# Where ScalarE stores the convolution's result among the rows of a softmax

**Trace summary.** How to read it: one execution, slowest core, us unless ns; L and a number is a source line. 1 busy time by engine, 2 the same in 40 slices (tenths; PEclk the granted TensorE clock), 3 DMA queues, 4 the chain that set the end, 5 groups by cost and what they waited for, 6 DMA issues and landing times.

```text
span 1821.7 us, 28651 instructions
## 1 busy us (share of the span) xinstructions
PE 1722.1 (95%) x7898; PEld 783.9 (43%) x7898; DVE 1255.0 (69%) x2940; ACT 910.0 (50%) x1771; POOL 993.3 (55%) x874
## 2 busy tenths in 40 slices
PE   7798999999999999999999999999999999999996
PEld 3344444444444444444444444444444444444442
DVE  4777676777776777767677767677777677776653
ACT  2345555445555544554544555544555554555532
POOL 3345655556655556555556555555665555655532
PEclk8999999999999999999999999999999999999998
DMA  6235344444334445434444434444434444544333
GB/s 189 63 75 109 81 103 104 102 108 117 86 94 104 103 101 121 95 86 104 103 101 115 106 81 103 104 101 109 116 85 95 104 101 103 122 90 87 85 72 90
DMA packets 537060, 183.16 MB, mean 101 GB/s; under 512 B 494656, under 2 KB 511552, under 8 KB 537024
## 3 DMA queue, kind: packets, MB, share of 16 engines
q1 hardware_dynamic: 532928, 174.34, 40.8%
q0 software_dynamic: 4096, 8.40, 2.0%
HBM read 23.21 MB, written 41.94 MB: 36 GB/s over the span
## 4 chain that ended last, share of the span: by engine, by line
PE 36%; ACT 21%; DVE 17%; issue 15%; SPq 1%; ACTq 1%; DVEq 0%; DMA 0%
PE mm L515 9%; PE mm L513 9%; PE mm L514 9%; ACT w_sb L791 5%; ACT n L778 4%; PE mm L580 4%; PE mm L581 3%; DVE s_max L1030 3%; DVE xe L935 3%; ACT v_hi L807 2%; ACT n_hi L785 2%; ACT w_sb L813 2%; ACT rstd L759 2%; ACT n_hi L798 1%; DVE ch_sum L966 1%
## 5 line engine op out<-in xcount | busy, mean ns | idle before, releaser
L422 POOL TENSOR_TENSOR n_lo<-n,n_hi 128x512 f16<-128x512 f32 x128 | 145.7, 1161 | 237.5 <-ACT n_hi L785 237.5
L429 POOL TENSOR_TENSOR w_sb<-w_sb 128x512 f16<-128x512 f32 x128 | 151.3, 1182 | 165.0 <-ACT w_sb L820 165.0
L436 POOL TENSOR_TENSOR n_lo<-w_sb,n_hi 128x512 f16<-128x512 f32 x128 | 148.4, 1159 | 147.0 <-ACT n_hi L798 147.0
L580 PE MATMUL mm<-tern,n2t_hi 128*128 128x512 f16 x512 | 195.6, 382 | 14.1 <-DMA n2t_lo<-n_lo 14.1
L513 PE MATMUL mm<-vo_hi,nt_hi 128*128 128x512 f16 x512 | 194.8, 380 | 3.3 <-DVE q_lo L1016 3.3
L581 PE MATMUL mm<-tern,n2t_lo 128*128 128x512 f16 x512 | 195.6, 382 | 0.0
L813 ACT ACTIVATE w_sb<-mm,s_bias 128x512 f32<-128x512 f32 x128 | 87.4, 683 | 215.8 <-DVE s_bias L1035 215.8
L513 PE MATMUL mm<-v_hi,pt_hi 128*128 128x512 f16 x512 | 194.1, 379 | 0.9 <-DVE res L1074 0.9
L515 PE MATMUL mm<-vo_hi,nt_lo 128*128 128x512 f16 x512 | 194.8, 380 | 0.0
L514 PE MATMUL mm<-vo_lo,nt_hi 128*128 128x512 f16 x512 | 194.6, 380 | 0.0
L513 PE MATMUL mm<-nt_hi,m_hi 128*128 128x512 f16 x512 | 194.6, 380 | 0.0
(11 more groups left out here) (129 smaller groups left out, 3418.1 us busy)
## 6 DMA issues: line engine op xcount, KB each, us to landing
out_h<-res SPq DMA_DIRECT2D x64, 256.0 KB, 2.3
out_h<-w_sb SPq DMA_DIRECT2D x64, 256.0 KB, 2.3
x_turn<-x_blk SPq DMA_DIRECT2D x32, 256.0 KB, 2.6
x_t<-x_turn SPq DMA_DIRECT2D x128, 64.0 KB, 2.0
w_sb<-in_w_qkv SPq DMA_DIRECT2D x8, 256.0 KB, 4.6
gathered_sb<-in_emb,idx POOLq DMA_INDIRECT x128
nt_hi<-n_hi SPq DMA_TRANSPOSE x128, 2.3
nt_lo<-n_lo SPq DMA_TRANSPOSE x128, 2.3
```

The costliest lines, as they stand in the source:

```text
L422: nc.gpsimd.tensor_tensor(out=n_lo[:, j, :], in0=n[:, j, :], in1=n_hi[:, j, :], op=ALU.subtract).then_inc(n_split, 1)
L429: nc.gpsimd.tensor_tensor(out=p_lo[:, j, :], in0=prob[:, j, :], in1=p_hi[:, j, :], op=ALU.subtract).then_inc(p_split, 1)
L436: nc.gpsimd.tensor_tensor(out=n2_lo[:, j, :], in0=n2[:, j, :], in1=n2_hi[:, j, :], op=ALU.subtract).then_inc(n2_split, 1)
L580: nc.tensor.matmul(dst[:, :], n2t_hi[:, c, half(j)], tern[:, c, :], start=(c == 0), stop=False)
```

**Timings so far.**

- median of 3 runs: 1820.08 us (1819.59 to 1820.11)
- the profiled execution's own time: 1823.54 us
- its span in the trace: 1821.7 us
- TensorE (PE) busy: 1722.1 us, 95%
- VectorE (DVE) busy: 1255.0 us, 69%
- GpSimd (POOL) busy: 993.3 us, 55%
- ScalarE (ACT) busy: 910.0 us, 50%
- mean granted TensorE clock: 0.99

**Reference program.**

```python
x  = emb_table[sequences] * sqrt(128) + positions      # (32, 512, 128)
x  = transpose(x, (0, 2, 1))
xc = conv1d(pad(x), conv_w) + conv_b                   # 3 taps
sel = softmax(m, axis=1)                               # m: x, or xc
ext = einsum('bjt,jk->bkt', sel, spos)
h  = concat([x, ext(x, spos0), xc, ext(xc, spos1)], axis=1)
h  = h + attention(layernorm(h))                       # q, k, v, softmax, output weights
h  = h + layernorm(h) @ w_ternary.T + ffn_bias
```

**Change tried.**

`store_conv`, ScalarE's copy of the convolution's result from PSUM to h with scale and bias, stood behind the exponential and halving of the fourth score block. It now stands between the third block's halving and the fourth block's exponential. The order of everything else, on ScalarE and on the other engines, stays.

```diff
                 if S:
                     score_exp(b, 2)
                     prob_half(b, 2)
+                if TW:
+                    store_conv(g, p)
+                if S:
                     score_exp(b, 3)
                     prob_half(b, 3)
                 if TW:
-                    store_conv(g, p)
                     store_ext(g, p, 0)
                     channel_exp(g, 1)
                     sel_half(g, 1)
```

**Forecast.** TensorE, busy 95%, was taken to lose time waiting for the stored convolution: 30 steps at 1.5 us give 45 us, 1775 us; GpSimd's path cut this to 30 x 1.2 = 36 us, so 1783 us, range 1772 to 1798.

**Outcome.** Run time went down by 2.5%.

The changed kernel took 1774.37 us (median of 4 runs, 1772.34 to 1775.60), the kernel before 1820.09 us beside it: 45.7 us less, a ratio of 0.9745 with a 95% interval of 0.9728 to 0.9762. The profiled execution took 1772.34 us.

The account below looks back on a forecast made before the run.

Parts of the forecast that it names:

- The main cause: TensorE at the first softpos extension: store starts 1.5 us sooner, wait shrinks from 1.9 to some 0.4 us per step.
- The slip of the fourth row: ScalarE's fourth exponential slips by at most the store's 0.67 us; its readers on TensorE come microseconds later.
- The term for GpSimd: GpSimd's remainder and bias additions before the attention addition: gain between 0.8 and 1.5 us per step, taken as 1.2.
- The way to the other side: GpSimd's path through the gathers already paces the step: 0.67 us added 30 times, 1840 us; slower by over 0.2%: 0.03.

**Why the prediction was right, and where a step of it failed.**

**The main cause, right.** Once per step TensorE, busy 95% of the time, stood idle at the first softpos extension (extension 0) until ScalarE had stored the convolution's result, which lay finished in PSUM for over 4 us: its last matmul starts at 921.79 and the store at 926.74. The change moved ScalarE's store ahead of the fourth row's exponential and halving. TensorE's wait fell from 1.92 to 0.31 us in a steady step (58.8 to 13.0 us in all), the period of a step from 54.10 to 52.49 us, the kernel from 1820.09 to 1774.37 us. The forecast was that the store would start right behind the third row's halving, 1.4 us after the start of that row's exponential instead of 2.96 us (923.78 to 926.74), with 0.4 us of wait left; it started 1.35 us after (893.76 to 895.11), with 0.30 us left.

**That it is TensorE's wait and not the earlier store as such.** VectorE waited for the same store (63.2 us in all). With the store left where it was and one feed-forward block put ahead of the extension on TensorE, so that TensorE had work in the meantime, the kernel took 1773.57 us, while VectorE's wait stayed at 63.6 us. With the store moved only past the fourth halving, the wait was 1.25 us and the time 1802.87 us; with it moved ahead of the third exponential too, no wait was left and the time was 1763.29 us. The time follows TensorE's wait through five sizes:

| store, or TensorE's order | TensorE's wait for the store, all steps | in a steady step | period of a steady step | time |
|---|---|---|---|---|
| before | 58.8 us | 1.92 us | 54.10 us | 1820.09 us |
| ahead of the fourth halving | 39.7 us | 1.25 us | 53.44 us | 1802.87 us |
| ahead of the fourth exponential (the change) | 13.0 us | 0.31 us | 52.49 us | 1774.37 us |
| as before, feed-forward block 2 ahead of the extension | 10.4 us | 0.18 us | 52.37 us | 1773.57 us |
| ahead of the third exponential | 2.4 us | none | 52.02 us | 1763.29 us |

The last row is TensorE's own work in a step, 52.02 us; wherever it waits, the period is that plus the wait plus 0.16 us (which a row of TensorE hides, as the last section shows). So neither before nor after the change does TensorE alone set the pace; a loop through its wait does: from attention on TensorE over VectorE's and ScalarE's layer norm and the next score rows to the store, and back to TensorE. With two extra GpSimd additions in front of the bias additions, which held one operation of that layer norm for 0.83 us, the next store came 0.82 us later and the steady wait rose from 0.31 to 1.17 us.

**The slip of the fourth row, right.** The forecast was that the fourth exponential would slip by at most the store's 0.67 us. It slipped by 0.31 us: it started 1.92 us after the third exponential (893.76 to 895.68) instead of 1.61 us (923.78 to 925.39). Its reader on TensorE, the queries, did not wait.

**The term for GpSimd, wrong.** The prediction took 30 steps at 1.5 us, 45 us, and cut it to 36, 1783 us, because "the attention addition that needs it" would be held up by GpSimd's bias additions, which come forward less than the rest. How far they come forward was right: between 0 and 0.7 us was said, 0.61 us was measured at their end. The dependency was misread. In the step that runs attention of sequence b, the bias additions prepare the residual of sequence b + 1, in the other of two buffers, and the attention addition waits for a count of 4b + 4, which the bias additions of the step before complete: what they write is read a whole step later. The rows before the change show it in the names: the bias addition writes `res`, the attention addition reads and writes `w_sb`, the other of two residual buffers. After the change the attention addition starts at 914.35, before the bias additions of that step end at 914.54. With one extra GpSimd addition of 1.26 us in front of them the time stayed within the noise of the change (1777.46 us, ratio to before 0.9754 against 0.9745, intervals overlapping), and the period of a steady step stayed at 52.49 us. Without the false term the sum is 45 us and 1775 us, 0.7 us from what was measured; with it, the forecast gave away a fifth of the gain. That 45 us comes so close is in part luck: a steady step gained 1.61 us and not 1.5, which over 30 steps is 48 us, and not every step gained alike; in the two profiled executions two early steps gained 4.85 and 3.18 us and some of the last nothing.

**The way to the other side, not taken.** The forecast named one way to a slower kernel: if GpSimd's chain through the gathers already paced the step, the slip of the fourth row would be added in each step. It did not pace it. After the change its remainder no longer waits for ScalarE in a steady step (starting at once at 904.08, where it had 0.71 us of idle time), so that chain did become GpSimd's own limit there. What hangs on it had the slack: extension 1 starts on TensorE 6.74 us later, at 910.82, and TensorE waited for that remainder's transpose in 2 steps only, 1.5 us in all.

**Still open.** No run made GpSimd's remainder alone later, so how much room that path has beyond the change is read from the trace and not shown. The uneven gains of the first and last steps were not tested either.

**What to carry to other kernels.**

In a loop where one engine is nearly always busy, list its waits by releaser: one that recurs at the same place in each step, and whose data is ready well before the releasing engine comes to it, is an ordering loss on the other engine, and is worth about its length times the number of steps, until the engine's own work per step (52.02 us here) or another wait sets the period. It can be taken away from either side: let the releaser do that piece first, or give the waiting engine other work meanwhile. Before a term is subtracted for a second chain, check for which iteration its semaphore count and its buffer are: with two buffers, the producer in view may serve the step after.

**What the runs showed of the hardware that had not been expected.**

**A tiny VectorE operation can be held by a running GpSimd addition, with no semaphore between them.** The operation on 128x4 elements reads two SBUF tensors. It lasted 0.16 us with GpSimd at rest, 0.99 us when, with two extra GpSimd additions in front of the bias additions, it started 0.98 us before GpSimd's last addition ended, and 0.55 us when, with two extra additions behind them, it started 0.53 us before; it ended with GpSimd's addition to 0.02 us each time. In the same stretch VectorE operations with one SBUF input ran at their usual length beside GpSimd: the statistics 0.69 us, the attention addition, whose other input is in PSUM, 0.75 us. As it stood in the chain to ScalarE's layer norm, the 0.83 us per step (30 x 0.83 = 25 us) carried most of the 27 us by which the kernel with two GpSimd additions in front was slower than the change. The Trainium skill, page "SBUF — State Buffer", section "Who interferes with whom", says that a VectorE instruction with two SBUF inputs contends with a GpSimd instruction that reads SBUF, and one with a single SBUF input, outside the two-port modes, does not; the trace agrees, 0.99 against 0.16 us for the first kind and an unchanged 0.69 us for the second.

The hold is not limited to small operations, nor to one addition. Early in the profiled execution of the kernel before, GpSimd ran its remainder and four bias additions without a pause, beside a VectorE operation with two SBUF inputs that takes 0.75 us elsewhere:

```profile
78.53 6.72 DVE L1010 CUSTOM_DVE_ANT_0 junk<-n,key_row,bqbk 128x512 f32<-128x512 f32 x1
...
78.65 1.18 POOL L415 TENSOR_TENSOR sel_n_lo<-chan,sel_n_hi 128x512 f16<-128x512 f32 x1
79.76 4.93 POOL L446 TENSOR_TENSOR res<-h,attn_bias 128x512 f32<-128x512 f32 x4
```

The operation lasted 6.72 us, until 0.56 us after the last addition (84.69 to 85.25); with two more additions in that row it lasted 9.21 us. In the same stretch of the changed kernel the two engines took turns instead: three such operations lasted 1.63 to 1.74 us, and the four additions 6.28 us. What decides between the two is not shown.

**A stall of TensorE costs a little more than its idle time shows.** Matmuls follow each other every 0.216 us, but each is recorded as 0.38 us long. After the change extension 0 starts 0.68 us after the last feed-forward matmul (895.24 to 895.92); 0.68 - 0.22 = 0.46 us is lost, where the row says 0.30. The kernel with the store ahead of the third exponential, which has no such wait, bears it out: its period is 52.02 us, 0.47 below 52.49. The other runs agree: before the change, with a wait of 1.92 us, the period is 2.08 us longer than 52.02. The whole kernel gained 11.1 us (1774.37 to 1763.29), between 30 x 0.31 = 9 us and 30 x 0.47 = 14 us, since not every step is a steady one. The Trainium skill, page "Perfetto Trace Analysis", section "Tensor Engine Instruction (MATMUL, LD_WEIGHTS)", says that the end in a TensorE row is estimated and not observed; the trace fits that, with 0.38 us recorded every 0.216 us.
